# Gamma of a chunk of rows begun two units ahead instead of three, with five places for the mixed rows and three for the mix's input

## The edit

Three constants change. The four quarters of chunk c's Gamma are computed in units 4c-2 to 4c+1, where before they were computed in units 4c-3 to 4c. The ring `zs` has five tiles where it had four, and the ring `xc` of the mix's input three where it had four.

```diff
-XS = 4
-ZS = 4
+XS = 3
+ZS = 5
...
-GLAG = 3
+GLAG = 2
```

## The computation

```python
xf = fftshift(fft2(x, norm='ortho'), axes=(-2, -1))
center = abs(xf).mean(axis=1)[:, h0:h0 + 7, w0:w0 + 7].reshape(B, 49)
params = relu(center @ w1 + b1) @ w2 + b2
kern = _aniso_kernels(params)                # 7 x 7, one for each image
filt = conv(real and imaginary part of xf, kern, zero padding 3)
rr, ii = einsum("bchw,oc->bohw", filt, wr)   # the same 256 x 256 mix for both parts
out = ifft2(ifftshift(rr + 1j * ii), norm='ortho').real + x
```

## Where the time went without the edit

| | |
|---|---|
| time, median of 3 runs | 1780.43 us (1777.26 to 1787.04) |
| the profiled execution: time, span | 1773.64 us, 1771.8 us |
| mean granted clock of TensorE | 0.976 of full speed |
| busy: TensorE / VectorE / ScalarE / GpSimd | 1686.6 / 1014.8 / 596.0 / 750.0 us |
| TensorE busy between 640 and 1080 us | 434.44 of 440.00 us |
| transfers | 541.51 MB, mean 306 GB/s |
| SyncE's queue waiting for stores (L369), for the mix (L360) | 1015.8 us in 198 waits, 290.0 us in 122 waits |
| VectorE's Gamma addition waiting for loads of x | 54.5 us in 9 waits |

### One profiled run, no edit

How to read it: one execution, slowest core, us unless ns; L and a number is a source line. 1 busy time by engine, 2 the same in 40 slices (tenths; PEclk the granted TensorE clock), 3 DMA queues, 4 the chain that set the end, 5 groups by cost and what they waited for, 6 DMA issues and landing times.

```text
span 1771.8 us, 35892 instructions
## 1 busy us (share of the span) xinstructions
PE 1686.6 (95%) x14658; PEld 1221.3 (69%) x14658; DVE 1014.8 (57%) x2205; ACT 596.0 (34%) x1017; POOL 750.0 (42%) x516
## 2 busy tenths in 40 slices
PE   4778999999999999999999999999999999999995
PEld 1346777776776777677777777777677777777774
DVE  0044775557744677446864477545774568755552
ACT  1333333333333333333334333333333333232221
POOL 0002435444443444443443544444444444555555
PEclk8878999999999999999999999999999999999998
DMA  9982999888997889978999889989899777788863
GB/s 368 395 333 94 335 328 343 323 317 319 339 330 269 322 322 329 355 259 316 327 327 349 312 300 331 338 320 325 316 334 347 281 239 267 277 277 316 291 236 119
DMA packets 149580, 541.51 MB, mean 306 GB/s; under 512 B 17394, under 2 KB 17657, under 8 KB 149418
## 3 DMA queue, kind: packets, MB, share of 16 engines
q1 hardware_dynamic: 112554, 404.99, 65.1%
q0 software_dynamic: 36864, 134.23, 19.2%
HBM read 404.94 MB, written 134.22 MB: 304 GB/s over the span
## 4 chain that ended last, share of the span: by engine, by line
PE 86%; DMA 3%; POOL 2%; SPq 2%; DVE 2%; ACT 2%; issue 1%; DVEq 0%; POOLq 0%
PE ps L465 49%; PE ps L494 8%; PE ps L515 7%; PE ps L482 7%; PE ps L425 5%; PE ps L564 2%; POOL res L403 2%; DMA xn<-in_xn 2%; PE ps L452 1%; SPq L351 1%; PE ps L620 1%; DVE zs L968 1%; PE ps L629 1%; SPq L377 1%; PE ps L556 1%
## 5 line engine op out<-in xcount | busy, mean ns | idle before, releaser
L403 POOL TENSOR_TENSOR res<-res,zs 128x1024 f32<-128x1024 f32 x256 | 603.4, 2357 | 932.9 <-DVE zs L968 930.2
L465 PE MATMUL ps<-wrt_sb,xc 128*128 128x256 f32 x4096 | 979.9, 388 | 0.0
L465 PEld LDWEIGHTS ps<-wrt_sb,xc 128*128 128x128 f32 x4096 | 761.0, 192 | 171.3 <-issue 64.9
L981 DVE TENSOR_TENSOR res<-res,ps 128x512 f32<-128x512 f32 x512 | 317.5, 682 | 410.7 <-PE ps L515 356.2
L667 ACT ACTIVATE zs<-ps 128x512 f32<-128x512 f32 x512 | 305.5, 597 | 696.8 <-PE ps L465 692.2
L968 DVE SCALAR_TENSOR_TENSOR zs<-zs,wt,ps 128x256 f32<-128x256 f32 x1024 | 412.3, 475 | 213.7 <-PE ps L494 213.5
L406 POOL DMA_DIRECT2D out<-res x256 | 146.4, 572 | 80.8 <-POOL res L403 71.6
L494 PE MATMUL ps<-dsb,expand_sb 8*128 8x256 f32 x2048 | 147.5, 402 | 14.2 <-issue 12.7
L515 PEld LDWEIGHTS ps<-comb_sb,turned 32*128 32x128 f32 x4096 | 126.3, 186 | 45.1 <-issue 45.1
L515 PE MATMUL ps<-comb_sb,turned 32*128 32x128 f32 x4096 | 150.8, 283 | 2.7 <-DVE res L981 2.7
L667 ACT ACTIVATE dsb<-ps 128x512 f32<-128x512 f32 x144 | 86.0, 597 | 169.6 <-PE ps L482 103.3
(11 more groups left out here) (123 smaller groups left out, 672.0 us busy)
## 6 DMA issues: line engine op xcount, KB each, us to landing
xc<-in_xc SPq DMA_DIRECT2D x256, 512.0 KB, 5.3
res<-in_xm SPq DMA_DIRECT2D x256, 512.0 KB, 4.8
out<-res POOLq DMA_DIRECT2D x256, 512.0 KB, 5.2
xn<-in_xn SPq DMA_DIRECT2D x224, 512.0 KB, 7.1
res<-in_xn SPq DMA_DIRECT2D x32, 512.0 KB, 13.7
fold_sb<-in_fold SPq DMA_DIRECT2D x1, 448.0 KB
spread_m_sb<-in_spread_m SPq DMA_DIRECT2D x1, 448.0 KB
comb_sb<-in_comb SPq DMA_DIRECT2D x1, 256.0 KB
```

The costliest lines, as they stand in the source:

```text
L403: nc.gpsimd.tensor_tensor(v, v, zs[:, t % ZS, :, :], ALU.add).then_inc(r_add, 1)
L465: last = mm(ps[:, pair, C * i:C * (i + 1)], xc[:, t % XS, h, P * n:P * (n + 1)], wrt_sb[:, h, :], start=(h == 0), stop=(h == CH - 1))
L981: tt(rows, rows, ps[:, 2 + i, :].rearrange("p (n o) -> p n o", o=OG), ALU.add).then_inc(gam_add, 1)
```

## On the chip

The kernel now needs 5.9% more time.

The changed kernel takes 1886.13 us, the median of 4 runs (1884.97 to 1894.47). The kernel before took 1783.74 us beside it, the median of 4 runs (1777.26 to 1788.18). The ratio is 1.0588 with a 95% interval of 1.055 to 1.0627: slower by 5.9%.

What follows compares the result with a forecast made beforehand. The prediction took TensorE to bound the kernel, busy for 434.44 of 440 us between 640 and 1080 us. It summed 1780 + 105 + 24 - 25 to about 1885 us, with a range of 1810 to 1945 us.

Steps and rivals of the forecast that it cites:

- GpSimd starts 8.5 us later: At a chunk's first unit, GpSimd's first tile must wait for Gamma's last quarter, ending at 920.11 instead of starting at 911.64 us.
- The fifth place of zs: In ring zs, the added place should hide GpSimd's 8.5 us later start from ScalarE.
- The mix waits 3.5 us in each of 30 chunks, 105 us: At a chunk's first tile, the mix's input lands at 934.8 us, the mix was to begin at 931.32 us.
- the price of the first store: In the queue of loads, 6.7 us from the first tile's store issue to the load of the mix's input.
- One late front load in six images, 24 us: The last piece of one front load, behind the same store, lands 7.1 us later; estimated 4 us more each.
- 25 us off because transfers would crowd each other less: Across the kernel, about 25 us subtracted by judgement, as transfers should crowd each other less once TensorE waits.
- The change gains almost nothing: Between 640 and 1080 us TensorE is busy 434.44 of 440 us, so almost no gain there.
- VectorE's 54.5 us of waiting for x: Between 640 and 1080 us, VectorE's 54.5 us of waits for loads of x were said to cost nothing.

## Review

### Why the prediction came out

Slower was forecast, by about 104 us, and the kernel became slower by 102.4 us (1783.74 to 1886.13 us). The path was the one foretold, but the sum agrees so closely by luck, because errors cancelled. In what follows, the mix is TensorE's product with the channel matrix, a front load is one of those that bring in a coming image piece by piece, and the spread is the product that writes a correction into banks of PSUM which Gamma's addition reads.

**The main cause.** With Gamma begun two units ahead, its last quarter is added only after the first unit of a chunk is weighed. GpSimd then stores the chunk's first tiles late, and SyncE's queue, which issues all loads in order behind those stores, brings the mix's input and the front loads too late for TensorE: 71.5 us of new waits for the mix's input and 29.5 us for front loads, and 33.4 us more of busy time, as the granted clock falls to 0.50 after 19 of these 44 waits. Three places instead of four for the mix's input, and five instead of four for the mixed rows, with Gamma early, cost nothing (ratio 0.9998, interval 0.9971 to 1.0024). Gamma late with four places each cost 3.4% (1.0343), by front loads alone. Both cost 5.9% (1.0588). With Gamma late and three places, but the mix's input and front loads taken out from behind the late store, the kernel was 1.6% faster than before (0.9841).

**GpSimd starts 8.5 us later: held.** It was 8.6 us in the chunk that was looked at. The fifth place of zs did hide it from ScalarE: with four, ScalarE waited 97.4 us for a place, with five 1.5 us.

**The mix waits 3.5 us in each of 30 chunks, 105 us: mis-sized.** It waited 71.5 us in 34 waits, in 24 of the chunks, with a mean of 3.0 us for each of these. Two steps of the sum failed. The first is that it added this wait to that for a front load. In the second chunk of six images TensorE waited 3.8 to 5.4 us for a front load, and the mix that followed did not wait: the 3.5 us of these six chunks, 21 us, were not paid. The second is the price of the first store. It was taken as 6.7 us from the store's issue to the load's, as among the regular stores of the kernel before. In 22 of the 30 chunks the first store, after a pause of 11 us or more in GpSimd's additions, let the load of the mix's input go after 3.3 us, at most after 5.6 us. The next store took 3.6 to 9.6 us, with a median of 7.1 us. So 48.5 of the 71.5 us fell on the second tile of the unit, and only 23.0 us on the first, where the forecast had put the whole wait.

**One late front load in six images, 24 us: half of it seen.** That one cost 25.0 us (six waits of 3.8 to 5.4 us). A second late front load, in the third chunk of an image, was overlooked. In the changed kernel it cost only 4.5 us, as the mix had waited shortly before in each of these chunks; with four places for the mix's input, where the mix doesn't wait, it cost 38.5 us.

**25 us off because transfers would crowd each other less: wrong in sign.** Landing got slower: 5.8 us for the mix's input where it was 5.3, 7.9 us for front loads where it was 7.1. The late stores and the loads behind them come in bunches: in the chunk that was looked at, the transfer engines were busy for 0.60 of the time from 955.53 to 970.00 us and for 0.99 from 972 to 985 us. What the slower landing cost was not measured by itself.

**The clock: left out.** The same matmuls took 33.4 us longer, and the mean granted clock was 0.962 where it was 0.976. A price of one wait that stops at its idle time is too low here by a third of it (33.4 us for 101.0 us of the two waits).

**"The change gains almost nothing", and VectorE's 54.5 us of waiting for x "cost nothing": wrong.** When Gamma was begun three units ahead, some of its additions waited for x, and TensorE's spread waited for the additions: 12.7 us before, 17.1 us with the places alone changed, and in the changed kernel these waits are gone (the spread idles 1.6 us in all, where it idled 14.2 us). With the loads also taken out from behind the late store the span was 20.5 us shorter than before, of which 11.9 us is idle time, 10.6 us of it these waits, and 8.6 us busy time.

So the sum was to be +105 +24 -25 = +104 us, and the profiled executions have +71.5 +29.5 -12.6 (the spread), -0.9 for other idle time and +33.4 in slower matmuls, which is +120.9 us, in an execution that is 8 us above its median against one that is 10 us below.

### What to carry to other kernels

Before delaying a step that gates a store, follow the store: look which loads stand behind it in an in-order queue, and compare the issue and landing of each with the instant of its use; the number of places mattered here only as far as it set that lead. If the queue is the link, changing the order of two loads can be worth more than another place: here it turned 5.9% slower into 0.9% slower, and with x loaded a tile later into 1.6% faster. And before two waits are added up, ask whether the first hides the second: here it did in six chunks. A wait of a few microseconds on a saturated TensorE should be priced with the slower matmuls behind it, here a third on top of the idle time, also a wait that reaches it through another engine.

### What was not expected of the hardware

The clock does not follow the length of a single wait. In the changed kernel a wait of 3.46 us before the mix at 862.56 us left its eight matmuls at 1.99 us, and one of 2.12 us before the mix at 1628.86 us made them 3.67 us.

```profile
862.56 1.99 PE L465 MATMUL ps<-wrt_sb,xc 128*128 128x256 f32 x8 [3.46 <-DMA xc<-in_xc]
...
1628.86 3.67 PE L465 MATMUL ps<-wrt_sb,xc 128*128 128x256 f32 x8 [2.12 <-DMA xc<-in_xc]
```

In the view by stretches, as above, the granted clock of the first eight is 1.00, and that of the second eight 0.54:

```profile
862.56:864.55 1.99, 1.99 (x9) 1.78 (x10) 1.92 (x3) 0.00 (x0) 1.70 (x1) 1.00 0.98 342
1628.86:1632.53 3.67, 3.67 (x12) 2.48 (x12) 1.64 (x4) 0.00 (x0) 0.98 (x2) 0.54 0.87 290
```

The time from a store's issue to the load of the mix's input that stands behind it was 3.3 us in 22 of 30 chunks for the first store, which follows a pause, and had a median of 7.1 us for the next one, for the same 512 KB. And GpSimd issued two of its 256 stores, the 114th and the 212th, 2.69 or 2.70 us after the addition had ended, in all six traces, where 0.30 us is usual. Why was not tried.
